# Conv, attention and recurrence in one kernel: attention's token parts formed two batches ahead, token-first products moved behind the transposes, conv's stacking copies cut in two by channel

## The chip, the cores and the metric

The kernel runs on one core of a Trainium2 chip. A core has TensorE (matrix products into PSUM, which the code uses as eight banks of 128 x 512 float32), VectorE, ScalarE and GpSimd (elementwise work), and SyncE, whose queue here only issues DMA transfers. The engines run independently and are ordered by semaphores alone. The metric is the device time of one execution in microseconds (us), the median of several runs.

## The reference

The input x is (32, 64, 32, 32): 32 batches, 64 channels, 1024 tokens. Three layers follow one another, each added to its input.

```python
# 1. conv (x group-normed first): u = x.reshape(B, 64, 1024)
h = einsum('bdl,de->ble', u, W_enc) + b_enc            # 512 channels
y = causal_conv(h, K)   # 32 taps per channel, by FFT  # K from dt, A, C
y = gelu(y + D * h)
g = y @ W_glu + b_glu;  g = g[..., :512] * sigmoid(g[..., 512:])
out = layernorm(h + g) @ W_dec + b_dec
# 2. attention on tokens, 8 heads of 16, 32 landmarks
q, k, v = split(layernorm(x) @ w_qkv)
a1 = softmax(q @ k_l.T); a2 = softmax(q_l @ k_l.T); a3 = softmax(q_l @ k.T)
out = a1 @ pinv(a2) @ (a3 @ v) + depthwise_conv(v, 33 taps)
out = x + out @ w_out + b_out
# 3. recurrence: y_t = sigmoid(BatchNorm(W x)_t + y_(t-1) @ V.T), 1024 steps
```

## The kernel before

**Stages.** They follow one another: preparation (to some 140 us), conv (to some 2370 us), token norm, landmarks and pseudo-inverse (to some 2900 us), attention (to some 3690 us), the norms of the third layer, and the recurrence (to the end). The change touches conv and attention.

**Conv.** The work is cut in 64 jobs: 16 groups of two batches, four chunks of 128 channels each. `step(g, j, ...)` is called on every engine for b = 4g + j, and each engine's queue holds its part of the step in the order written there; a loop runs eight steps a turn. Within one step different jobs are in different phases: the gated product (L475 to L477, f16, in a high and a low part) of job b, the Toeplitz product of job b + 4, the encoding (L451, L452) of job b + 5. The path of a job is: encoding, ScalarE's output into `zs` (L560, `z_out`), VectorE's 32x32 block transposes into `zw` (L699, `to_blocks`), SyncE's copies of `zw` into `zz` (`stack`, L431 and L432), the Toeplitz products (L468), ScalarE's gelu (L566) back into the same `zw`, VectorE's transposes into `y` (L706), the high and low part (L571, L710).

`stack(job)` issues eight copies: for each of four blocks of 32 partitions one into the lower 32 rows and one, shifted by a column, into the upper 32 rows of a 64-row block of `zz`, each over all 2112 columns. A column belongs to one of 32 channels (66 columns each), so columns 0 to 1055 are channels 0 to 15. `toeplitz(job, c, kk)` handles channels 8 kk to 8 kk + 7 into PSUM bank `R[kk % 2]`; the four calls lie at four places of TensorE's step. Group kk = 0 waits until all eight copies have landed. From kk = 2 on a group waits for the gelu that empties its bank, kk - 2. The gelu of a job writes over the columns of `zw` that the copies read; it need not wait for them, since kk = 0 has.

SyncE's order in a step is: the input loads (L400 in every fourth step, L412 in another), the copy of `zs` into `z` (L419, behind a wait for `z_sb` and `sv`), then `stack(b + 5)`. ScalarE's `z_out` waits for that copy (`z_copied`) before it writes the half of `zs` again. `hold` is a wait of TensorE with a count behind it.

**Attention.** Batch p = 2 bb + h + 1 handles batch bb of half h. I call those with h = 0 even and those with h = 1 odd, after the loop's names. `xs[:, h, :]` holds the tokens of a batch as an f16 high part (64 partitions, written by ScalarE's `high`, L1479) and an f16 low part in the other 64 (VectorE's `low`, L1606, which reads the high part). TensorE's order is: scores `sim3` (L1320) of the first four heads, `sim1` (L1331, L1332), the back part of the batch before (L1341, L1354, L1363), the residual (L1373, L1374), in even batches `output` (L1407, L1409), transposes of the first exponential (L1383, `transpose3`), `sim3` of the other four heads, the first weighted sum (L1394), then `front` of the next batch: G (L1418), v (L1425, L1426) and v token-first, `vt` (L1432, L1433); then the second transposes (L1383) and the second weighted sum (L1394).

ScalarE's order near the end of a batch is: copies of the first transposes (L1506, `columns3`), the second exponential (L1486, `exp3`), the copies of G (L1512), v (L1518) and vt (L1523), the copies of the second transposes (L1506), `high` of the batch after next. VectorE's is: the transposition of the residual (L1698), in odd batches a sum of `sim1` (L1642) and `low` of the next batch, the maximum of `sim3` (L1613) for `exp3`, sums and the first weighted output (L1664), the low part of G (L1620), the transposition of v into blocks (L1626, `blocks`), the second weighted output (L1664). In even batches `low` stands ahead of `output` (L1674).

The banks of a batch are handed out by the list `USES` (L1227): use k takes bank k modulo 8, and an engine's count of emptied banks follows the list's order. `filled` waits for TensorE to have finished a use, `emptied` for the reader to have emptied it.

## Time and profile before

| | us |
|---|---|
| median of 3 runs | 4515.04 (4513.81 to 4515.71) |
| the profiled execution | 4486.09 |
| its span, first to last instruction | 4484.5 |
| TensorE busy in the span | 3494.7 (78%) |
| VectorE busy | 2432.5 (54%) |
| ScalarE busy | 1709.4 (38%) |
| GpSimd busy | 546.2 (12%) |

Busy time is the time in which an engine worked on an instruction; issuing a DMA is not counted. A share is an average over stages that are bounded differently, so it has to be read stage by stage. The chain that ended last leads back through the recurrence only, which the change does not touch. The granted clock is TensorE's, as a share of 2.4 GHz; the mean over the span is 0.857.

### The profile page before, as it was taken

What the parts mean: (1) busy time and instruction counts of PE and PEld (TensorE: products, weight loads), DVE (VectorE), ACT (ScalarE), POOL (GpSimd) and SP (SyncE); (2) the same over time, 40 slices, a digit from 0 to 9 for tenths busy, and PEclk for the clock granted to TensorE, in tenths of its full rate; (3) what the DMA queues carried; (4) which work ended last, traced back from release to release, by engine and by line L of the source; (5) the groups of instructions that cost most, each with busy time, mean ns of one, the idle gap of its engine ahead of it and who ended that gap; (6) DMA issues with size and microseconds to landing.
All of it is one profiled execution on the core that took longest, in us unless ns stands there. A gap on an engine that the chain in (4) does not pass through costs nothing. (4 is left out here: it accounts for less than half of the span.)

```text
span 4484.5 us, 105873 instructions
## 1 busy us (share of the span) xinstructions
PE 3494.7 (78%) x42622; PEld 1953.1 (44%) x42622; DVE 2432.5 (54%) x3696; ACT 1709.4 (38%) x3362; POOL 546.2 (12%) x475
## 2 busy tenths in 40 slices
PE   0379999999999999999993655599899987455554
PEld 0234444444444444444441345466666653222322
DVE  6255656666656666656644743377777765221121
ACT  0234444444443444444433300045445544333332
POOL 0001111111111111111111100022222210000000
PEclk9689999999999999999996756699999999555555
DMA  6554454444444444444504200000000000000000
GB/s 118 101 125 102 101 123 102 112 116 102 114 109 102 114 113 102 118 105 104 123 20 106 52 4 5 9 10 9 9 9 14 9 10 0 1 19 0 19 19 19
DMA packets 95127, 285.57 MB, mean 64 GB/s; under 512 B 34603, under 2 KB 42931, under 8 KB 74259
## 3 DMA queue, kind: packets, MB, share of 16 engines
q1 hardware_dynamic: 91347, 269.04, 25.4%
q0 software_dynamic: 3392, 10.89, 1.0%
q8 instruction: 301, 4.93, 0.5%
q14 instruction: 87, 0.71, 0.1%
HBM read 49.02 MB, written 25.37 MB: 17 GB/s over the span
## 5 line engine op out<-in xcount | busy, mean ns | idle before, releaser
L475 PE MATMUL ps<-conv_hi,cw_glu_hi 128*128 128x512 f16 x2048 | 782.7, 382 | 22.7 <-issue 21.4
L477 PE MATMUL ps<-conv_hi,cw_glu_lo 128*128 128x512 f16 x2048 | 780.8, 381 | 8.7 <-issue 8.7
L476 PE MATMUL ps<-conv_lo,cw_glu_hi 128*128 128x512 f16 x2048 | 780.6, 381 | 0.0
L1906 PE MATMUL ps<-rn_yx,fw_vw 128*32 128x32 f32 x4096 | 331.4, 252 | 315.7 <-ACT rn_yx L1917 313.5
L468 PE MATMUL ps<-conv_zz,cw_toep 64*32 64x64 f32 x16384 | 299.4, 221 | 137.6 <-DMA conv_zz<-conv_zw 106.2
L1906 PEld LDWEIGHTS ps<-rn_yx,fw_vw 128*32 128x32 f32 x4096 | 193.5, 141 | 453.7 <-ACT rn_yx L1917 451.3
L706 DVE STREAM_TRANSPOSE conv_y<-conv_zw 128x512 f32<-128x512 f32 x256 | 159.4, 680 | 422.4 <-ACT conv_zw L566 421.9
L468 PEld LDWEIGHTS ps<-conv_zz,cw_toep 64*32 64x32 f32 x16384 | 256.6, 109 | 270.2 <-issue 270.2
L1917 ACT ACTIVATE rn_yx<-ps 64x32 f32<-64x32 f32 x1024 | 194.6, 190 | 427.2 <-PE ps L1906 427.0
L566 ACT ACTIVATE conv_zw<-ps 128x512 f32<-128x512 f32 x256 | 151.2, 597 | 517.8 <-PE ps L468 517.8
L476 PEld LDWEIGHTS ps<-conv_lo,cw_glu_hi 128*128 128x128 f16 x2048 | 201.3, 98 | 285.6 <-issue 90.6
L475 PEld LDWEIGHTS ps<-conv_hi,cw_glu_hi 128*128 128x128 f16 x2048 | 200.6, 98 | 275.6 <-issue 63.1
L576 ACT ACTIVATE conv_th<-ps,cw_bglu 128x512 f32<-128x512 f32 x256 | 174.9, 683 | 353.8 <-PE ps L477 353.6
L477 PEld LDWEIGHTS ps<-conv_hi,cw_glu_lo 128*128 128x128 f16 x2048 | 201.2, 98 | 244.9 <-issue 5.4
L1925 DVE TENSOR_SCALAR rn_yx<-fw_xn 64x512 f32 (+1 forms) x64 | 37.9, 592 | 483.9 <-PE ps L1906 483.4
L504 PE MATMUL ps<-conv_sv,cw_wc 128*128 128x512 f32 x512 | 269.2, 607 | 3.5 <-DVE conv_sv L726 3.5
L717 DVE TENSOR_SCALAR conv_th<-conv_th 128x512 f32<-128x512 f32 x256 | 106.7, 417 | 288.7 <-ACT conv_th L576 288.6
L699 DVE STREAM_TRANSPOSE conv_zw<-conv_zs 128x512 f32<-128x512 f32 x256 | 256.2, 1121 | 0.8 <-DVE conv_y L706 0.7
L710 DVE SCALAR_TENSOR_TENSOR conv_lo<-conv_y,conv_hi 128x512 f16<-128x512 f32 x256 | 229.0, 937 | 47.5 <-ACT conv_hi L571 47.4
L582 ACT ACTIVATE conv_sq<-conv_sv 128x512 f32<-128x512 f32 x256 | 160.8, 628 | 235.2 <-DVE conv_sv L726 235.2
L662 POOL TENSOR_TENSOR conv_qs<-conv_sq 128x512 f32<-128x512 f32 x64 | 109.5, 1711 | 1082.0 <-ACT conv_sq L582 1082.0
L1584 POOL TENSOR_TENSOR at_e<-at_e,at_sm 128x512 f32<-128x512 f32 x128 | 159.3, 1250 | 578.3 <-DVE at_sm L1643 578.3
(336 smaller groups left out, 5651.9 us busy)
## 6 DMA issues: line engine op xcount, KB each, us to landing
conv_zz<-conv_zw SPq DMA_DIRECT2D x256, 264.0 KB, 5.1
conv_zz<-conv_zw SPq DMA_DIRECT2D x256, 263.9 KB, 5.3
conv_z<-conv_zs SPq DMA_DIRECT2D x64, 1024.0 KB, 6.6
conv_xio<-in_x_dram SPq DMA_DIRECT2D x64, 256.0 KB, 5.1
prep_xall<-in_x_dram SPq DMA_DIRECT2D x8, 1024.0 KB, 28.1
conv_tokens<-conv_xio POOLq DMA_DIRECT2D x32, 256.0 KB, 2.9
aw_x<-conv_tokens SPq DMA_DIRECT2D x8, 1024.0 KB, 22.6
attn_residual<-tn_res SPq DMA_DIRECT2D x32, 256.0 KB, 3.1
```

The source lines that it names most:

```text
L468: mm = pe.matmul(out, w.toep[C * r:C * r + C, 2 * c + q, ch, :], zz[C * r:C * r + C, q, ch, :, 1:], start=True, stop=True)
L475: pe.matmul(o, w.glu_hi[:, k, col], cell(t.hi, par, k, j), start=(k == 0), stop=False)
L476: pe.matmul(o, w.glu_hi[:, k, col], cell(t.lo, par, k, j), start=False, stop=False)
L477: return pe.matmul(o, w.glu_lo[:, k, col], cell(t.hi, par, k, j), start=False, stop=(k == CH - 1))
L504: pe.matmul(D[0], w.wc[:, m, :], t.sv[:, m % 2, :], start=(m == 0), stop=(m == CH - 1)).then_inc(s.dec, 1)
L576: act.activation(t.th[:, m % 2, :], G[2 * (m % 2) + 1], ACT.Tanh, scale=0.5 / SC, bias=w.bglu[:, CH + m:CH + m + 1]).then_inc(s.th, 1)
L582: act.activation(t.sq[:, m % 2, :], t.sv[:, m % 2, :], ACT.Square).then_inc(s.sq, 1)
L699: dve.transpose(zw[:, :, n // 2, 1 + 16 * (n % 2):17 + 16 * (n % 2)].rearrange("p i k -> p k i"), t.zs[:, c % 2, n, :].rearrange("p (k l) ...
L706: dve.transpose(t.y[:, n, :], zo[:, 16 * n:16 * n + 16, :].rearrange("p k i -> p (k i)")).then_inc(s.yt, 1)
L710: dve.scalar_tensor_tensor(out=cell(t.lo, par, c, n), in0=t.y[:, n, :], scalar=YSC, in1=cell(t.hi, par, c, n), op0=ALU.mult, op1=ALU.subtr ...
L1906: mm = pe.matmul(ps[k:k + Q, n % 8, 0:B], f.vw[:, k:k + Q], t.yx[:, n, :], start=True, stop=True)
L1917: act.activation(t.yx[0:C, (n + 1) % NCH, :], ps[0:C, n % 8, 0:B], ACT.Sigmoid).then_inc(s.y, 1)
```

## The change

In conv, `stack` issues sixteen copies instead of eight, first those of columns 0 to 1055, then those of the rest, with a semaphore for each half. Group kk = 0 waits for the first half, kk = 2 for the second. The first gelu of a job (L566, on ScalarE) and SyncE's copy of `zs` into `z` (L419) now wait for the second half. In attention, `USES` has the second transposes ahead of `vt`, the `vt` part of `front` becomes `tokens_first` and stands behind the second transposes on TensorE and behind their copies on ScalarE. `high` moves from the end of a batch to a place ahead of the second exponential, behind a wait for the second scores; `low` moves behind `blocks` and now forms what the batch after next needs.

```diff
@@ conv, SyncE
                     if high:
                         c, to = (j - 1) % 4, par if j == 0 else 1 - par
+                        sp.wait_ge(stacked[1], (b + 5 if nxt else b + 4) * 16 * 8)
+                        sp.sem_inc(s.sp_passed, 1)
                         sp.wait_ge(s.z_sb, (b + 4) * KK)
...
-                    for r in range(2):
-                        for q in range(2):
-                            src = t.zw[Q * (2 * r + q):Q * (2 * r + q) + Q, :]
-                            sp.dma_start(t.zz[C * r:C * r + Q, q, :], src).then_inc(s.stack, 16)
-                            sp.dma_start(t.zz[C * r + Q:C * r + C, q, 1:COLS], src[:, 0:COLS - 1]).then_inc(s.stack, 16)
+                    for u in range(2):
+                        lo, hi = COLS // 2 * u, COLS // 2 * (u + 1)
+                        first = max(lo, 1)
+                        for r in range(2):
+                            for q in range(2):
+                                src = t.zw[Q * (2 * r + q):Q * (2 * r + q) + Q, :]
+                                sp.dma_start(t.zz[C * r:C * r + Q, q, lo:hi], src[:, lo:hi]).then_inc(stacked[u], 16)
+                                sp.dma_start(t.zz[C * r + Q:C * r + C, q, first:hi], src[:, first - 1:hi - 1]).then_inc(stacked[u], 16)
@@ conv, TensorE
-                    if kk == 0:
-                        hold(pe, s.passed, s.stack, (job + 1) * 16 * 8)
+                    if kk % 2 == 0:
+                        hold(pe, s.passed, stacked[kk // 2], (job + 1) * 16 * 8)
@@ conv, ScalarE, gelu
                     if kk == 0:
                         reached(act, s.yt, job * KK)
+                        act.wait_ge(stacked[1], (job + 1) * 16 * 8)
@@ attention, the list of banks
-        ("v", "a"), ("v", "a"), ("vt", "a"), ("vt", "a"), ("e3t", "a"), ("e3t", "a"), ("av", "v"), ("-", "-")]
+        ("v", "a"), ("v", "a"), ("e3t", "a"), ("e3t", "a"), ("vt", "a"), ("vt", "a"), ("av", "v"), ("-", "-")]
@@ attention, TensorE: front keeps G and v; the rest of its body is tokens_first
                     transpose3(p, 1, kind)
+                    if kind != "last":
+                        tokens_first(p, 1 - h, kind)
                     weighted(p, h, 1, kind)
@@ attention, ScalarE
                     columns3(p, 0, kind)
+                    if kind != "last" and (not isinstance(bb, int) or bb < HB - 1):
+                        filled(act, p, use("sim3", 3))
+                        high(bb + 1, h)
                     exp3(p, 1, kind)
                     if kind != "last":
                         front(p, 1 - h, kind)
                     columns3(p, 1, kind)
-                    if kind != "last" and (not isinstance(bb, int) or bb < HB - 1):
-                        high(bb + 1, h)
+                    if kind != "last":
+                        tokens_first(p, 1 - h, kind)
@@ attention, VectorE
-                    dve.wait_ge(s.xhi, p + 1)
+                    dve.wait_ge(s.xhi, p)
...
                         softmax1(p, h, 1, link)
-                        low(p, bb, 1)
                         output(p, bb - 1, kind)
...
                         softmax1(p, h, 1, link)
-                        if kind != "last":
-                            low(p, bb if h == 0 else bb + 1, 1 - h)
...
                         blocks(p)
+                    if kind != "last" and (not isinstance(bb, int) or bb < HB - 1):
+                        low(p + 2, bb + 1, h)
                     weighted(p, 1, link, kind)
```

Ahead of the first batch, `low(0, 0, 0)` becomes `low(1, 0, 0)`, `low(2, 0, 1)` follows `blocks(0)`, and `tokens_first(0, 0, "front")` follows `front(0, 0, "front")` on TensorE and ScalarE.

## Rows read from the trace of the kernel before

**Rows 1.** Windows, conv's loop: length, busy (count) by engine, clock, DMA share, GB/s
```profile
300.00:2200.00 1900.00, 1809.88 (x21070) 891.01 (x21069) 1181.01 (x1604) 845.40 (x1307) 269.86 (x199) 0.99 0.45 109
```

**Rows 2.** Waits of L468 on TensorE from 290 to 2260 us: total, times
```profile
  DMA conv_zz<-conv_zw: 32.1, 42
```

**Rows 3.** Order in time, one conv step: start us, length us, engine, line
```profile
1260.31 0.56 SPq L431 DMA_DIRECT2D conv_zz<-conv_zw  x1
...
1267.46 1.28 SPq L432 DMA_DIRECT2D conv_zz<-conv_zw  x1
...
1273.66 1.11 PE L468 MATMUL ps<-conv_zz,cw_toep 64*32 64x64 f32 x64 [0.42 <-DMA conv_zz<-conv_zw]
1274.82 0.60 ACT L566 ACTIVATE conv_zw<-ps 128x512 f32<-128x512 f32 x1 [0.85 <-PE ps L468]
...
1279.49 1.10 PE L468 MATMUL ps<-conv_zz,cw_toep 64*32 64x64 f32 x64
...
1285.76 1.26 ACT L560 ACTIVATE conv_zs<-ps,cw_benc 128x512 f32<-128x512 f32 x2 [0.60 <-PE ps L452]
```

**Rows 4.** The page's DMA issues: count, size, median us to landing
```profile
conv_z<-conv_zs SPq DMA_DIRECT2D x64, 1024.0 KB, 6.6
```

**Rows 5.** Order in time, the second and the fifth job of conv
```profile
185.08 5.90 PE L468 MATMUL ps<-conv_zz,cw_toep 64*32 64x64 f32 x256 [17.83 <-DMA conv_zz<-conv_zw]
191.62 2.79 ACT L560 ACTIVATE conv_zs<-ps,cw_benc 128x512 f32<-128x512 f32 x4
...
268.28 1.93 PE L468 MATMUL ps<-conv_zz,cw_toep 64*32 64x64 f32 x64 [6.17 <-DMA conv_zz<-conv_zw]
```

**Rows 6.** Order in time, the end of an odd batch of attention
```profile
3287.95 0.38 PE L1320 MATMUL ps<-at_xs,at_glo 128*128 128x512 f16 x1
3288.84 1.28 DVE L1606 SCALAR_TENSOR_TENSOR at_xs<-aw_x,aw_lnb,at_xs 64x1024 f16<-64x1024 f16 x1
3290.15 1.22 DVE L1613 TENSOR_REDUCE at_m<-ps 128x1 f32<-128x1024 f32 x1
3291.61 0.38 PE L1426 MATMUL ps<-at_xs,aw_wv_lo 128*128 128x512 f16 x1
3291.66 1.11 ACT L1486 ACTIVATE at_e<-ps,at_b 128x1024 f32<-128x1024 f32 x1 [3.50 <-DVE at_b L1614]
3292.99 1.09 PE L1383 MATMUL ps<-aw_ident,at_e 128*128 128x128 f32 x8
3294.19 1.10 ACT L1523 ACTIVATE at_vt<-ps 128x512 f32<-128x512 f32 x2
3294.35 2.08 DVE L1626 STREAM_TRANSPOSE at_vb<-at_v 128x1056 f32<-128x1056 f32 x1
3295.14 1.12 ACT L1506 ACTIVATE at_e3t<-ps 128x512 f32<-128x512 f32 x2
3296.32 2.00 PE L1394 MATMUL ps<-at_vt,at_e3t 128*128 128x64 f32 x16 [2.25 <-ACT at_e3t L1506]
```

**Rows 7.** Order in time, the end of an even batch
```profile
3275.07 2.00 PE L1394 MATMUL ps<-at_vt,at_e3t 128*128 128x64 f32 x16 [0.99 <-ACT at_e3t L1506]
3277.10 0.28 DVE L1664 SCALAR_TENSOR_TENSOR at_avb<-ps,at_r,aw_pairmask 128x64 f32<-128x64 f32 x1 [1.91 <-PE ps L1394]
```

**Rows 8.** Windows in attention: two undisturbed intervals, 13 pairs, a slow stretch
```profile
3270.36:3290.04 19.68, 18.28 (x130) 13.69 (x130) 15.76 (x28) 11.89 (x22) 5.45 (x6) 1.00 0.01 3
3290.04:3317.19 27.15, 24.07 (x155) 15.28 (x154) 21.07 (x36) 13.08 (x23) 7.28 (x7) 1.00 0.07 16
2995.23:3625.18 629.95, 573.32 (x3643) 390.91 (x3642) 482.34 (x807) 324.38 (x572) 160.91 (x157) 0.96 0.04 11
3248.00:3254.00 6.00, 6.00 (x26) 4.20 (x26) 2.48 (x5) 0.94 (x2) 0.00 (x0) 0.50 0.00 0
```

**Rows 9.** L1606 and L1479, each line's own entry: ns min/median/max
```profile
L1606 DVE SCALAR_TENSOR_TENSOR at_xs<-aw_x,aw_lnb,at_xs x32: 1278/1283/2174, 2902.9 to 3645.6; 64x1024 f16<-64x1024 f16 x28, 64x1024 f16<-64x1024 f32 x4
L1479 ACT ACTIVATE at_xs<-aw_x,aw_lnb x32: 1142/1146/1161, 2901.7 to 3632.3; 64x1024 f16 x28, 64x1024 f16<-64x1024 f32 x4
```

More of the change, by code:

```diff
@@ L368, in conv @@
         s = sems(nc, ctx, "conv", "xin0 xin1 xo0 xo1 zc0 zc1 st0 st1 u nl z_ps z_sb xt tp_ps gelu yt hi lo glu th gl sv sq pool "
-                                  "stack dec vps dout var ln rstd ml fin passed sp_passed")
+                                  "stk0 stk1 dec vps dout var ln rstd ml fin passed sp_passed")
+        stacked = (s.stk0, s.stk1)
         x_in, xo_in, z_copied, stored = (s.xin0, s.xin1), (s.xo0, s.xo1), (s.zc0, s.zc1), (s.st0, s.st1)
@@ L1426, in front, with tokens_first @@
                         pe.matmul(o, a.wv_lo[:, :], x, start=False, stop=True).then_inc(s.ps, count(kind, k, "p"))
+                def tokens_first(p, h, kind):
                     for e in range(2):
@@ L1464, in _ @@
                 front(0, 0, "front")
+                tokens_first(0, 0, "front")
                 batch(0, 0, "first")
@@ L1519, in front, with tokens_first @@
                                        scale=1.0 / SC).then_inc(s.aa, count(kind, k, "a"))
+                def tokens_first(p, h, kind):
                     for e in range(2):
@@ L1553, in _ @@
                 front(0, 0, "front")
+                tokens_first(0, 0, "front")
                 high(0, 1)
@@ L1713, in _ @@
                 dve.wait_ge(s.edge, 1)
-                low(0, 0, 0)
+                low(1, 0, 0)
                 front(0, "front")
                 blocks(0)
+                low(2, 0, 1)
                 batch(0, 0, "first")
```

## The prediction

> **What bounds the kernel now.** I read the profile's page first, then the busy time by stage, then, inside the two stages that the change touches, the waits of one line at a time and the order in time. In the conv stage TensorE is busy 1809.88 of 1900 us at a granted clock of 0.99, while VectorE has 1181 and ScalarE 845 [rows 1]: TensorE sets the pace, so only time in which TensorE stands still is to be had. In the loop and its ends the Toeplitz products stood waiting for the stacking copies 42 times, 32.1 us together [rows 2]. In attention, over 13 pairs of batches (629.95 us, 48.46 us a pair) TensorE is busy 573 us at a clock of 0.96 [rows 8]; there the waits sit in front of the second weighted sum of each batch, behind ScalarE [rows 6, 7]. The span is 4484.5 us and the execution took 4486.09; the median of the runs shown, 4515.04, is 28.95 us above. I make the sum against the profiled execution and take the difference over to the median unchanged.
>
> **Conv, the copies in two halves.** One step of the loop, read in time [rows 3]: SyncE issues the first copy at 1260.31 and the eighth at 1267.46; the first costs it 0.56 us, the eighth 1.28. The first channel group (kk 0) starts at 1273.66 after 0.42 us of waiting for the copies, so the whole transfer takes T = 13.3 us from its first issue. The first issues are cheap and the later ones cost what the transfer behind them lets through: 1.3 us for 264 KB. Half a copy should thus cost SyncE about 0.65 us; sixteen are 10.5 us instead of 8.4, and the last byte lands as now, give or take 0.5. The first half of the channels lands some 5 us before T. Group kk 2, which alone needs the second half, starts 5.83 us after kk 0 (1279.49 against 1273.66), so with the old wait gone (0.8 us on average) it still comes over 4 us behind T. All 32.1 us go; bounds 0 and 32.1, and I take 32, as nothing else was late at kk 0.
>
> Each added wait, and who stands behind it. TensorE's second one (kk 2) is covered by those 4 us. ScalarE's wait before the first gelu of a job is for T; that gelu ran at 1274.82, 1.16 us behind T, and comes at most 0.8 earlier on average (32.1/42): 0.4 us of cover, and beyond it the next group that needs gelu 0's bank is kk 2, which has 4 us. SyncE now waits for T before the copy of z; on its queue behind it stand only that copy and, a step later, the next stacking. The z copy lands 6.6 us after issue [rows 4], 1280.3 in this step, and the ScalarE output that overwrites its source starts at 1285.76: 5.5 us of cover. The input loads are ahead of the wait and come some 2 us later, with half a step before them. Cost of the waits: 0, at worst 0.4 us in each of 59 steps, 24 us.
>
> The Trainium skill, "DMA: Bandwidth & Descriptors", section "Anatomy of one DMA", puts some 2 us of fixed cost on every DMA, which speaks against cutting them up. If these fixed parts stood one behind the other, its formula 2.0 us + bytes/436 GB/s would give 8 x 2.6 = 21 us for the eight; the whole transfer took 13.3 [rows 3], so they overlap here.
>
> **Conv, the first five jobs.** Nothing else covers the transfer there: in the second job the four groups start at 185.08 and take 5.90, 1.48 each; the next outputs (L560) start at 191.62, 6.54 behind T [rows 5]. Afterwards two groups lie under the transfer, gelu 0 starts at T (0.6), kk 2 and kk 3 follow (1.48 each) and the last gelu ends near T + 4.5: 2.0 us earlier. But for three of the four jobs that output must also wait for the z copy, which now is issued only at T and lands 5 to 6.6 us later: of the 2.0 there stay 0 to 1.5, I take 0.7. The fifth job waited 6.17 us with other products behind it and gains the 5 us by which the first half is earlier. Sum 2 + 3 x 0.7 + 5 = 9; bounds 3 and 15.
>
> **Attention, the odd batch** [rows 6]. The chain to the second weighted sum is: VectorE forms the low part (L1606, 1.28 at 3288.84) although both score products it blocks were issued by 3287.95; then the maximum (L1613, 3290.15), the exponential (L1486, 3291.66), then on ScalarE the copies of G, of v, of v token-first (L1523, 1.10, start 3294.19), of the transposes (L1506, 3295.14, 1.12), and the weighted sum at 3296.32 after 2.25 us of idle TensorE. The low part leaves this place: 1.28 earlier from the maximum on. The token-first copies go behind the transposes' copies: 3295.14 - 3294.19 = 0.95. What is late next: the transposes (L1383). They started at 3292.99 when the exponential and its read-out had ended, and so could at 3291.7; but TensorE's v product (L1426) ends at 3291.99. From there they take 1.09 and end at 3293.1; ScalarE, with the v copies done at 3294.19 - 1.28 = 3292.9, turns to them at once and ends 1.12 later, 3294.1. The token-first products, which lay between 3291.99 and 3292.99 and so take 1.0 at most, end at 3294.1 too, and there the weighted sum starts. So 2.2 us less, and an idle time of at most 0.3. 15 such batches: 33 us.
>
> **The even batch** [rows 7]. There the low part was not on this chain (VectorE waits for the output product behind it). Only the 0.95 of the token-first copies goes; the idle 0.99 before the sum at 3275.07 becomes 0.1. 16 x 0.9 = 14 us.
>
> **What the moved parts cost where they go.** The high part (ScalarE, 1.15 [rows 9]) moves in front of the second exponential, where ScalarE stood idle 3.50 us [rows 6]; it needs the scores to be out (3288.2) and ends at 3289.4, the exponential comes at 3290.4. The low part moves behind the block transposes (L1626, 3294.35 + 2.08, afterwards 1.28 earlier, ends 3295.2) and ends at 3296.4; the product that VectorE waited for anyway ends at 3296.2. In the even batch VectorE was idle 1.91 us there [rows 7] and the product comes 0.9 earlier: 1.01 is left for 1.28, 0.3 us late, hidden before the next maximum by the score products in between. VectorE is busy 15.8 of 19.7 us in the one interval and 21.1 of 27.2 in the other [rows 8], so after the gain it is still not the bound. Cost 0; at worst 0.5 us a batch, 15 us.
>
> The low part took 1.28 at its median but 2.17 at most [rows 9]. The Trainium skill, "SBUF — State Buffer", section "Who interferes with whom", says that a VectorE instruction with two SBUF inputs contends with a GpSimd one that reads SBUF, the later one blocking; by that rule the long ones met GpSimd's scaling, and in the new place nothing of GpSimd's scaling is left to meet.
>
> **The clock.** The undisturbed pair is 19.68 + 27.15 = 46.83 us at clock 1.00 in both intervals; the mean pair is 48.46 at 0.96 [rows 8]. The 1.63 us between them is TensorE running at its lower level, 1.2 instead of 2.4 GHz, behind the 2.25 us idle of an odd batch (from 3248 to 3254 the granted clock is 0.50), and the long low parts. The even batch's 0.99 us idle behind the same transposes is followed by an interval at 1.00. Afterwards the odd one idles 0.3 at most. 13 x 1.63 = 21 us; bounds 0 and 21, I take all of it.
>
> **Sum.** 32 + 9 + 33 + 14 + 21 = 109 us: 4486.09 becomes 4377, and 4515.04 becomes 4406, 2.4% faster.
>
> **Rivals.** (1) The clock still falls in attention, since the products are only regrouped: for it, that transposes and a remainder of idle time still stand together; against it, the even batch. 109 - 21 = 88: 4427. (2) VectorE or ScalarE becomes attention's bound: the low part is late behind the block transposes and each batch gives back 1 us through the maximum and the exponential. 109 - 31 = 78, and with 21 of the clock gone with it 57: 4458. For it, VectorE's long unbroken runs; against it, 3.9 us of its idle time in 19.7. (3) Slower: the issue cost on SyncE is per copy and not per byte. Sixteen at 1.3 are 20.8 us and the second half lands 12 us later than T; ScalarE's first gelu waits for it, then kk 2: 12 + 0.6 - 4 - 1.2 = 7.4 us a step, 59 steps, 437 us, less 77 of the rest: 4875. By the same rule the sign turns once the second half is some 6.5 us behind T (1.9 us a step against 109). Against it, the first issue costs 0.56. (4) The halves wait for the same landing, since the copies interleave and all land at the end, and only attention gains: 68: 4447. Against it, an issue costs what the transfer ahead lets through [rows 3], so they are served in turn.
>
> **Chances.** Forecast 0.66, rival 1 0.15, rival 2 0.08, rival 3 0.04, rival 4 0.05, none of these and no change 0.02. What a measurement of this kernel can tell from no change is about 0.2%, 9 us. Faster 0.93, same 0.02, slower 0.05. The forecast's own range is 4390 to 4425 by the bounds of the small terms; to leave out no more than 2 in 10 it reaches over rival 1 and most of 4: 4388 to 4450.
>
> **What would show it.** In the changed profile: the stacking line has about twice the issues, near 0.6 us each; the wait of the Toeplitz line for the copies is near 0 in the loop and the first five waits shrink by about 5 us each; the z copy is issued some 5 us later. In attention the weighted sum's wait for the transposes' copies is 0.1 to 0.3 instead of 0.99 and 2.25, the pair is near 43.7 us and the granted clock there is 1.00 nearly throughout. Wrong it is if the outputs L560 wait for the z copy in the loop, if gelu 0 waits for a copy by more than 1 us, if VectorE's low part is what the next maximum waits for, or if the clock still falls once a pair.

## The result, and the profile after

The changed kernel takes 4286.24 us (median of 4 runs, 4282.64 to 4286.89) where the kernel before takes 4514.43 (4507.33 to 4515.71): the ratio is 0.950, with a 95% interval of 0.948 to 0.951, some 228 us less. 4406 had been predicted, with a range of 4388 to 4450. The direction came as forecast and so, nearly, did the attention part as a whole. The conv part brought three times what was forecast.

The profiled execution after took 4286.8 us. Its span is 4285.2, where the span before is 4484.5, so the two traces explain 199.3 us; the other 29 are the distance of the profiled execution before from its own median, which the kernel after doesn't have. I divide the 199.3 at places that both traces have:

| stretch | before | after | difference |
|---|---|---|---|
| start of the span to the first LayerNorm sum of conv (L509, after L515) | 297.61 | 283.85 | -13.8 |
| from there to the last such sum | 2064.4 | 1948.6 | -115.8 |
| to the first G product of attention (L1418, after L1425) | 540.2 | 541.4 | +1.1 |
| the 32 G products, first to last | 752.2 | 681.1 | -71.1 |
| to the end of the span | 830.1 | 830.3 | +0.3 |

The loop of conv first. These are windows from the first to the last of its LayerNorm sums: the stretch, its length, busy us (instructions) of TensorE, its weight loads, VectorE, ScalarE and GpSimd, then the granted clock, the DMA share and GB/s. Before:

```profile
297.61:2362.00 2064.39, 1969.87 (x22211) 964.77 (x22209) 1252.70 (x1707) 901.37 (x1392) 295.73 (x219) 0.99 0.43 105
```

and after, with the 1900 us that answer to [rows 1] below it:

```profile
283.85:2232.42 1948.57, 1944.21 (x22211) 956.33 (x22209) 1257.67 (x1707) 900.47 (x1393) 297.20 (x219) 1.00 0.43 111
...
300.00:2200.00 1900.00, 1898.41 (x21787) 934.79 (x21786) 1242.53 (x1683) 887.08 (x1371) 289.61 (x213) 1.00 0.44 113
```

The same 22211 products lie in both stretches. TensorE's idle time falls from 94.5 us (2064.39 - 1969.87) to 4.4, which is 90.1, and its busy time by 25.7: together the 115.8. A turn of eight steps took 266 to 269 us before and takes 251.2 after, every step 31.4. The 25.7 has two parts. Before, the loop has eight stretches of some 3.4 us at half clock, in which a product that otherwise takes 0.38 us takes 0.63; eight times 1.7 are 13.6 us, and after there is no such stretch. The other 12 are, by my estimate, tails: gated products start every 0.21 us and last 0.38, so that they overlap, and each of 86 standstills (40 + 32 + 7 + 7 in the waits below) shows one uncovered end of some 0.17 us as busy. That would make 14.6, so the estimate is of the right size and no closer.

What ended the idle time stands in TensorE's waits: releaser, us in total, times, longest. From 300 to 2200 us before:

```profile
PE ps L468 <- DMA conv_zz<-conv_zw: 31.5, 40, 1.6
PE ps L468 <- issue: 28.3, 32, 3.2
PE ps L475 <- issue: 21.4, 7, 3.4
PE ps L477 <- issue: 8.7, 7, 1.4
```

and in the same stretch after:

```profile
PE ps L510 <- DVE conv_sv L733: 1.6, 2, 1.4
```

The first of the four lines is the one that the prediction worked with [rows 2]. The other three, 58.4 us, are "issue": time in which TensorE waited for nothing that the profile shows. They went too, and the prediction had no word for them.

Now one step after, in order of time (start, length, engine, line, operation), as in [rows 3]:

```profile
934.20 0.56 SPq L437 DMA_DIRECT2D conv_zz<-conv_zw  x1
...
943.70 0.59 SPq L438 DMA_DIRECT2D conv_zz<-conv_zw  x1
...
947.05 1.11 PE L474 MATMUL ps<-conv_zz,cw_toep 64*32 64x64 f32 x64
947.61 0.51 SPq L422 DMA_DIRECT2D conv_z<-conv_zs  x1
948.32 0.60 ACT L573 ACTIVATE conv_zw<-ps 128x512 f32<-128x512 f32 x1 [0.47 <-PE ps L474]
...
952.87 1.10 PE L474 MATMUL ps<-conv_zz,cw_toep 64*32 64x64 f32 x64
...
959.14 1.27 ACT L566 ACTIVATE conv_zs<-ps,cw_benc 128x512 f32<-128x512 f32 x2 [0.60 <-PE ps L458]
```

The sixteen issues take 10.1 us at some 0.59 each; group 0 starts without a wait; the z copy is issued at 947.61, that is 13.4 us behind the first copy (T, the landing of the whole stack, as was forecast); gelu 0 waits for TensorE and not for a copy in this step; and the encoding's output isn't held by the z copy. The copies and the z copy on the page (count, KB each, median us to landing; [rows 4] has the z copy before):

```profile
conv_zz<-conv_zw SPq DMA_DIRECT2D x768, 132.0 KB, 2.4
conv_z<-conv_zs SPq DMA_DIRECT2D x64, 1024.0 KB, 5.0
```

Attention after, windows as in [rows 8]: 13 pairs of batches, then an even interval and an odd one.

```profile
2884.57:3454.90 570.33, 547.64 (x3642) 378.54 (x3642) 480.16 (x807) 325.83 (x572) 138.23 (x156) 1.00 0.05 12
...
3148.00:3166.75 18.75, 18.28 (x130) 13.78 (x130) 17.12 (x30) 12.07 (x22) 5.34 (x6) 1.00 0.02 3
3166.75:3191.91 25.16, 23.84 (x154) 15.33 (x154) 19.83 (x34) 13.09 (x23) 5.29 (x6) 1.00 0.08 19
```

A pair is 570.33 / 13 = 43.9 us, at a clock of 1.00 over all thirteen.

### The profile page after: what moved, and what is told of

Read it like the earlier page. It is cut to its first block and busy times, and to the rows that moved or that the text cites. A ratio compares the mean times of both kernels' runs of the same rounds, so it can differ in the third digit from the quotient of the medians.

```text
span 4285.2 us, 106668 instructions
## 1 busy us (share of the span) xinstructions
PE 3439.2 (80%) x42622; PEld 1931.6 (45%) x42622; DVE 2433.5 (57%) x3696; ACT 1711.6 (40%) x3362; POOL 521.8 (12%) x475
## 5 line engine op out<-in xcount | busy, mean ns | idle before, releaser
L573 ACT ACTIVATE conv_zw<-ps 128x512 f32<-128x512 f32 x256 | 150.4, 596 | 372.9 <-PE ps L474 301.1
L1604 POOL TENSOR_TENSOR at_e<-at_e,at_sm 128x512 f32<-128x512 f32 x128 | 133.5, 1048 | 532.1 <-DVE at_sm L1663 532.1
```

## What the "issue" gaps are

One gap of the loop before, in TensorE's order of time:

```profile
969.83 1.11 PE L468 MATMUL ps<-conv_zz,cw_toep 64*32 64x64 f32 x64 [0.80 <-DMA conv_zz<-conv_zw]
970.86 1.13 PE L504 MATMUL ps<-conv_sv,cw_wc 128*128 128x512 f32 x2
971.92 1.11 PE L468 MATMUL ps<-conv_zz,cw_toep 64*32 64x64 f32 x64
976.01 0.38 PE L475 MATMUL ps<-conv_hi,cw_glu_hi 128*128 128x512 f16 x1 [2.98 <-issue]
```

The gated product L475 has its operands; what it lacks is itself. The DMA queues of the profile show why. The queue of kind "instruction" (q8) moved 191 packets of 16 KB in the 63 steps of the loop, some three a step. Of the windows 970 to 973 and 973 to 974 the queue view says (packets, MB, share of the 16 DMA engines):

```profile
q1 hardware_dynamic: 152, 0.97, 101.6%
...
q1 hardware_dynamic: 42, 0.21, 51.1%
q8 instruction: 1, 0.02, 6.8%
```

In the first window the data queue has all engines and q8 nothing; the code arrives at 973 to 974, and TensorE goes on at 976.0, having run out of what it held at 973.0.

When the code was asked for is seen in the wait itself. `hold` is a wait followed by a count, `pe.sem_inc(passed, 1)` (L103), and this count is an instruction of TensorE's sequencer: the trace has its time. Of each step the first pair of these events belongs to the wait for the stacking copies. Line L103 in the window 969 to 970 before (engine, operation, count, duration, first and last start):

```profile
L103 PEldq EVENT_SEMAPHORE  x2: 51/51/51, 969.5 to 969.7; - x2
```

and in the window 942 to 943.5 after:

```profile
L103 PEldq EVENT_SEMAPHORE  x2: 51/51/51, 942.8 to 943.0; - x2
```

Before, the sequencer passes the wait at 969.5 and the product runs at 969.83: 0.3 us of lead. After, it passes at 942.8 and the product runs at 947.05: 4.3 us of lead. This is not the moment at which the first half lands: its last copy was issued at 938.61 and landed 2.5 us later, so the wait was already over when the sequencer reached it. The changed kernel's sequencer isn't stopped there at all, and it gets no further ahead of group 0 than some 4.3 us (3.3 to 4.4 over the loop). The next code load comes behind this passage in both, at 973 to 974 before (above), at 944 to 945 after:

```profile
q1 hardware_dynamic: 68, 0.19, 87.0%
q8 instruction: 1, 0.02, 8.1%
```

So the theory that I arrived at: the wait at group 0 stops TensorE's sequencer and with it the request for the code behind; as long as the wait is for all copies, the sequencer passes it only 0.3 to 1.3 us before the engine arrives there, and whatever the load then takes beyond the products at hand is idle time. The Trainium skill, "Advanced Engine Details and Errata", section "Sequencer and Instruction Queues", describes a sequencer that reads instructions and pushes them into a queue ahead of the engine; that is the lead seen here, 4.3 us against 0.3. When I began the experiments this was theory A (S in the later expectations); B (later L) was that long packets of the copies keep the code load waiting; C (later Z) that the z copy does, which before is issued ahead of T.

## The experiments

Each kernel is the kernel before with what is said, unless another is named, and each ratio is against the kernel before. "A turn" is eight steps of conv's loop, mean of seven turns.

### The conv part and the attention part alone

conv_only has the change's conv and the old attention, attn_only the reverse.

> Conv's part of the change alone (attention as before). Both theories below need it as their base. The changed kernel's conv loop ran every step in 31.4 us where it had been 33.4 on average, and its start was 13.8 us shorter; if the two parts do not touch each other, this one is worth 116 + 14 = 130 us, so some 4385 us against 4514. If part of the gain needed attention's half (it can not by place, only by the alignment of the clock), it is under 120.

> Attention's part of the change alone (conv as before). The 32 fronts of attention lay 752.2 us apart before (first to last) and 681.1 after: 71 us, so about 4443 us. The predicted sum of its steps was 68: 33 odd, 14 even, 21 clock. The loop of conv must show its old gaps.

Measured: conv_only 4359.44 us, ratio 0.9704 (0.9676 to 0.9732), 136 us less where 130 were expected; attn_only 4414.53, ratio 0.9821 (0.9796 to 0.9847), 81 less where 71 were. In the traces conv_only has the conv of the changed kernel to within 1 us (loop 1948.9 against 1948.6, first sum at 282.83 against 283.85), and attn_only its attention (679.5 against 681.1). The product of the ratios is 0.953 against the measured 0.950: the parts are independent within the intervals, and the surprise is in conv.

### The cut alone

cut_only issues the half copies, but TensorE waits for all sixteen at group 0 with one semaphore; the z copy stays ahead of T.

```diff
-                        hold(pe, s.passed, s.stack, (job + 1) * 16 * 8)
+                        hold(pe, s.passed, s.stack, (job + 1) * 16 * 16)
```

> Only the cutting: sixteen copies of half the columns, but the first Toeplitz group waits for all sixteen, and the copy of z and the first gelu wait for nothing new. Theory A (TensorE's instruction stream runs ahead of the array; the wait at kk 0 stops it, so the code behind it is loaded only once the wait is over, and the load is then exposed as issue gaps of up to 3 us): the wait stays, so the gaps stay; loop waits for the copies of about 30 us and issue gaps of about 58 us on TensorE, time 4500 to 4520. Theory B (long packets of the copies hold up the load of instructions, and packets of half the length let it through): the issue gaps go (58 us and the clock falls behind them), the wait for the copies stays: about 4445.

Measured 4449.06 (two runs), ratio 0.9902 (0.9871 to 0.9933), 46 us less; a turn 262.0. Theory A had said no gain. The time is near B's 4445, but B counted from the first median (some 70 us less), and the trace isn't B's, which had all issue gaps gone and the waits for the copies left as they were. TensorE's waits from 300 to 2150 us:

```profile
PE ps L471 <- issue: 22.0, 17, 2.5
PE ps L478 <- issue: 18.2, 7, 3.8
PE ps L471 <- DMA conv_zz<-conv_zw: 15.9, 18, 1.5
PE ps L480 <- issue: 4.5, 6, 1.7
```

Short copies leave 44.7 of the 58 us of issue gaps. B alone falls; so does A in its strict form, since half of the waits for the copies and a quarter of the gaps went. The edit also moves something that it doesn't name: sixteen issues take longer than eight, and the z copy comes some 1 to 2 us later in its step (table below), so this run alone doesn't say which of the two, length or z copy, brought the gain.

### Group 0 later

late_kk0 moves the call `toeplitz(job, j, 0)` one call of TensorE's order back, behind the decoding product of the same step.

```diff
-                    if nxt:
-                        toeplitz(job, j, 0)
                     if glu:
                         decode(b, 0)
                     if nxt:
+                        toeplitz(job, j, 0)
                         toeplitz(job, j, 1)
```

> The kernel before with the first Toeplitz group moved behind the decoding product of the same step (1.02 us of TensorE work), eight whole copies, nothing else. The copies have then mostly landed when it comes: the waits of under 1 us go and those of 1.5 us shrink to 0.5. Theory A: with the wait go the issue gaps behind it; the steps fall from 33.4 us to near 31.5, time about 4410 to 4430. Theory B: packets are as long as before, the issue gaps of 58 us stay; only some 25 us of waiting go: about 4490.

Measured 4483.35, ratio 0.9969 (0.9949 to 0.9989); a turn 266.3. The waits for the copies went down by 20.5 us, and the issue gaps grew by 27, to 85.0, of which the largest stand here (300 to 2150 us):

```profile
PE ps L468 <- issue: 42.0, 22, 4.0
PE ps L475 <- issue: 29.4, 7, 4.4
...
PE ps L468 <- DMA conv_zz<-conv_zw: 9.4, 8, 1.4
```

A had forecast that the gaps go with the waits (4410 to 4430), B some 4490; A's forecast failed, and what follows was read from the trace afterwards. Moving the product doesn't move T, and the sequencer, which is ahead, is stopped until T as before. The later the group, the fewer products are left behind the wait for the time of the load. In one step the sequencer passes at 962.3, group 0 follows at 962.61, the load is at 966 to 967, and L475 stands 4.27 us. Before, TensorE ran on for 3.2 us from the start of group 0 until it stood (969.83 to 973.03: group 0, decoding, group 1); here it is 2.0 us (962.61 to 964.62: group 0 and group 1), which is less by the decoding product that now comes ahead.

### The wait put back, and the z copy moved, one at a time

both_at_kk0 is conv_only with one thing undone: TensorE waits for both halves at group 0. z_behind is the kernel before with one thing added, SyncE's wait for the whole stack ahead of the z copy. z_free is conv_only without that wait.

```diff
# both_at_kk0, against conv_only
-                    if kk % 2 == 0:
-                        hold(pe, s.passed, stacked[kk // 2], (job + 1) * 16 * 8)
+                    if kk == 0:
+                        for u in range(2):
+                            hold(pe, s.passed, stacked[u], (job + 1) * 16 * 8)
# z_behind, against before
+                        sp.wait_ge(s.stack, (b + 5 if nxt else b + 4) * 16 * 8)
+                        sp.sem_inc(s.sp_passed, 1)
```

> The changed conv with one thing put back: TensorE again waits for both halves of the stacking copies at channel group 0. The half copies, SyncE's wait before the z copy and ScalarE's wait stay; attention is the old one. In the kernel with the conv part alone TensorE showed no gap in the loop; in the one with cut copies and the old single wait it showed 44.7 us of issue gaps and 14.4 us of waits for the copies. Theory S (the wait at group 0 stops TensorE's sequencer until T, so the code behind it is loaded too late, whatever else moves): gaps as there, some 45 us, ratio near 0.990. Theory Z (the load is late because the z copy, issued before T, stands ahead of it on the DMA engines): with the z copy behind T the issue gaps go, under 10 us, about 15 us of waits for the copies stay: 15 to 25 us above the conv part alone, ratio 0.974 to 0.977. Theory L (the long packets of the whole copies hold the load up): as Z here.

> The kernel before with one addition: SyncE waits until the whole stack has landed before it issues the z copy. Whole copies, one wait at group 0. Theory S: the 58 us of issue gaps stay, ratio 0.998 to 1.002. Theory L: they stay as well. Theory Z: the issue gaps and the half-clock stretches behind them (14 us) go, the waits for the copies (30 us) stay or shrink a little: 70 us less, ratio 0.982 to 0.986.

> The conv part alone, but without SyncE's new wait: the z copy is issued right behind the stacking copies as before, some 3 us ahead of T. Theory S: the sequencer is past group 0 well before T, so nothing changes against the conv part alone, ratio near 0.970. Theory Z: the z copy again stands ahead of code loads, the second one of the step above all (it comes some 4 us behind group 0): gaps of 20 us or more return, ratio 0.975 or above. Theory L: as S.

| kernel | copies | group 0 waits for | z copy | ratio (95%) | a turn | waits for copies, issue gaps (300 to 2150 us) |
|---|---|---|---|---|---|---|
| before | whole | all | ahead of T | 1 | 267.3 | 29.9, 58.0 |
| z_behind | whole | all | at T | 0.9866 (0.9835 to 0.9897) | 259.8 | 26.8, 21.7 |
| cut_only | halves | all | ahead of T | 0.9902 (0.9871 to 0.9933) | 262.0 | 15.9, 44.7 |
| both_at_kk0 | halves | all | at T | 0.9843 (0.9823 to 0.9863) | 258.4 | 27.7, 16.1 |
| z_free | halves | first half | ahead of T | 0.9700 (0.9676 to 0.9723) | 251.8 | 0, 2.2 |
| conv_only | halves | first half | at T | 0.9704 (0.9676 to 0.9732) | 251.3 | 0, 0.2 |

None of S, Z and L fits alone. Two of S's forecasts failed here: both_at_kk0 was to keep some 45 us of gaps and has 16.1, z_behind was to bring nothing and brings 56 us. Z came near in z_behind and failed in the other two: the gaps of both_at_kk0 were to be under 10, and z_free was to lose what it keeps. The place of the wait is the larger cause: with halves it costs 10.2 us a turn where the z copy is ahead of T (cut_only against z_free) and 7.1 where it is at T (both_at_kk0 against conv_only), in time some 60 us (0.970 to 0.984). Without the stop the z copy's place hardly matters, 251.8 against 251.3. Under the stop it is worth 7.5 us a turn with whole copies, where it takes 36 of the 58 us of gaps away, and 3.6 with halves. The length of the copies by itself, with the z copy at T in both, is worth 1.4 (z_behind against both_at_kk0). So long gaps come mostly where two things meet: the sequencer stopped until T, and at T a data queue filled by z; mostly, as z_behind still has one of 2.7 us. The loads of the seven or eight steps from 940 to 1210 us show it, in us behind the first stacking issue. The passages are L103's events, a load is the start of its packet; of each step the first one behind the passage is taken, and one step a turn, where a load lies just ahead, is left out. Group 0 runs 12.3 to 13.7 behind the first issue, in some steps of the last two kernels 10.5.

```
                 passage of the wait   first code load     z copy issued
before           12.5 to 13.2          14.5 to 16.8        8.6 to 11.0
late_kk0         12.5 to 13.2          14.3 to 16.9        8.6 to 11.1
cut_only         12.0 to 12.2          14.2 to 16.8        10.3 to 11.9
z_behind         12.4 to 12.9          13.8 to 15.1        12.6 to 13.1
both_at_kk0      11.9 to 12.3          13.3 to 14.4        12.2 to 12.6
three_quarters   9.8 to 10.0           11.3 to 11.8        14.4 to 15.0
after            7.2 to 8.6            8.9 to 11.7         12.2 to 13.3
```

Under the stop and with the z copy behind T the load follows the passage by 1.3 to 2.6 us; with it ahead of T by 1.3 to 4.8, most in the steps that load inputs as well. A gap follows where the load is later than TensorE's stock of products, the 3.2 us behind group 0 before and the 2.0 in late_kk0.

### A stop that ends a little earlier than T

three_quarters is conv_only with a cut at three quarters of the columns, so that group 0 waits for 75% of the transfer.

```diff
-                        lo, hi = COLS // 2 * u, COLS // 2 * (u + 1)
+                        lo, hi = (0, COLS * 3 // 4) if u == 0 else (COLS * 3 // 4, COLS)
```

> The conv part alone, cut unevenly: the first part of each copy is three quarters of the columns, the second one quarter; TensorE waits for the first part at channel group 0 and for the second at group 2. So the stop of its sequencer ends later than with halves but earlier than T. With halves the first code load of a step came 8.2 to 11.2 us behind the first stacking issue and TensorE had no gap; with one wait for everything it came 12.5 to 14.4 us behind it and a turn of 8 steps took 7.2 us longer. Theory S (the load follows the release of the stop by 1 to 2 us, and TensorE has work queued until some 16 us behind the first issue): load at 11 to 12.5, no gap, a turn at 251.2 to 252.5, ratio near 0.970. Rival (the gap grows in proportion to how late the release is): half of 7.2 us a turn, 28 us in the loop, ratio near 0.976.

Measured 4401.03, ratio 0.9757 (0.9734 to 0.9779), which by itself is the rival's figure. The trace puts the loop between the two forecasts and nearer to the theory: 1960.7 us against 1948.9, where the rival had 28 us more; a turn 252.9, just above the theory's 252.5; loads at 11.3 to 11.8 behind the first issue, where the theory had 11 to 12.5; and in place of no gap there are

```profile
PE ps L474 <- issue: 7.7, 12, 1.3
```

Of the 43 us of spans against conv_only (4399.9 and 4356.9), 11.8 lie in the loop and 10.6 in the first jobs, where a larger first part lands later; 12.7 lie in the unchanged attention (766.9 against 754.2, the clock of that stage) and the other 7.9 in stages without a change. So the ratio doesn't tell the two apart; the loop does, by one trace. There a passage 9.8 to 10.0 us behind the first issue, mostly some 3 us ahead of group 0, is nearly as good as the 4.3 us of a sequencer that isn't stopped.

### Is SyncE's wait needed?

after_z_free is the changed kernel without the wait ahead of the z copy.

> The changed kernel, both parts, without SyncE's wait ahead of the z copy. In the conv part alone that wait made no difference (0.9704 with it, 0.9700 without). Theory S: here too, 4286 us, ratio 0.949 to 0.951. Rival (the wait pays in the first jobs or in the input steps, hidden before by the spread of the runs): 5 us or more longer, ratio 0.951 or above.

Measured 4295.07 (4292.11 to 4296.95), ratio 0.9522 (0.9502 to 0.9542); the changed kernel has 0.9496 (0.948 to 0.9512). The loop is 1953.3 us against 1948.6, with 3.0 us of issue gaps against none. That is the rival's figure (0.951 or above). The intervals touch, but the runs lie 5 us apart at the least and the trace has the place for it: the wait is worth some 5 us. No version here beats the changed kernel.

### Attention in two parts

tf_only moves only v token-first behind the second transposes, hl_only only the high and low parts.

> Attention with v token-first moved behind the second transposes, the high and low parts where they were; conv as before. By the steps of the prediction each of 31 batches loses the 0.95 us of the token-first copies from its chain: 29 us; the idle time before the odd batch's second weighted sum goes from 2.25 to 1.3 us, and whether the clock still falls behind it (21 us) is open: 29 to 50 us less, ratio 0.989 to 0.9935, the wait before the even batch's second sum 0.1. Rival (the chain is set by the low part and the maximum in the odd batch, and the transposes can't start earlier for it): only the even batches gain, 14 us, ratio near 0.997.

> Attention with the high and low parts formed two batches ahead, v token-first where it was; conv as before. The whole attention change took 72.7 us out of the 32 fronts (752.2 to 679.5) and the token-first part alone 57.9 (to 694.3). Theory P (the prediction's terms): each of 15 odd batches loses the 1.28 us of the low part, 19 us, and as the idle time before its second weighted sum goes from 2.25 to about 1.0, which the even batches show without a half-clock stretch, the 21 us of the clock go too: 40 us, fronts near 712, ratio 0.990 to 0.993. Rival Q (the parts are worth what the other leaves, since the half-clock stretches are already gone with the token-first part): 15 us, fronts near 737, ratio 0.996 to 0.998.

```diff
# tf_only, TensorE's part (ScalarE's is alike, and USES as in the change)
                     transpose3(p, 1, kind)
+                    if kind != "last":
+                        tokens_first(p, 1 - h, kind)
                     weighted(p, h, 1, kind)
# hl_only, VectorE's part (ScalarE's high moves ahead of exp3)
+                    if kind != "last" and (not isinstance(bb, int) or bb < HB - 1):
+                        low(p + 2, bb + 1, h)
                     weighted(p, 1, link, kind)
```

| kernel | ratio (95%) | 32 G products, first to last | a pair at full clock |
|---|---|---|---|
| before | 1 | 752.2 | 46.83 |
| tf_only | 0.9879 (0.9857 to 0.9901) | 694.3 | 26.17 + 18.70 = 44.87 |
| hl_only | 0.9888 (0.9865 to 0.9911) | 711.2 | 25.65 + 19.67 = 45.32 |
| both (attn_only) | 0.9821 (0.9796 to 0.9847) | 679.5 | 25.17 + 18.73 = 43.90 |

The rival of tf_only (only even batches gain) falls: its odd and its even interval are each 0.98 us shorter. The rival of hl_only falls too: 711.2 is the 712 that the prediction's terms gave, though not by their way, as those had the clock at full and hl_only still falls to half clock often. At full clock the parts are worth 1.96 and 1.51 us a pair, 3.47 together, and 2.93 when both are there. Over the whole stretch they sum to more than both give (57.9 + 41.0 = 98.9 against 72.7). A part of that is the half-clock stretches, which can go but once: before, there are 16 of them with 75 us in these 752, in hl_only 13 with 48, in tf_only and attn_only one with 3.4. So the token-first part alone cures the clock, and the high and low parts alone do so in part. hl_only also goes against an argument of the prediction, that 0.99 us of idle time behind the transposes leaves the clock alone: it stands 0.99 us in even and 1.08 in odd batches there, and about every second pair the clock falls some 2 us behind each. In tf_only it stands 0.45 at most, and the clock doesn't fall from 3000 to 3500 us.

## Why the prediction was wrong

**Conv's loop, 32 us: this step failed.** Its own term was right, 31.5 of the waits for the copies are gone and none came in their place. What it left out stood in its own rows: TensorE was busy 1809.88 of 1900 us [rows 1], 90 us idle, and the waits of L468 for the copies made 32 of them [rows 2]. The sentence "nothing else was late at kk 0" was never held against the other 58, and the bounds of the term, 0 and 32.1, left no room for them. They were the issue gaps, 58.4 us, which hung on the same wait: with the sequencer 4.3 us ahead instead of 0.3 they all went. And with the gaps went the eight stretches at half clock, 13.6 us; the clock was priced in attention only, the 0.99 of [rows 1] read as full. With the tails the loop gave 58.4 + 25.7 = 84 us more than forecast, of the 90 by which the two traces differ more than forecast. The cause of the gaps is shown by single edits (both_at_kk0, z_behind) and by the times of passage and load; that a half-clock stretch comes from a gap is read from their order only: each of the eight starts between 0.6 us before and 1.4 us behind the end of an issue gap of 2.9 to 3.5 us, and six other gaps of 2.7 to 3.0 us have none. One such stretch, in order of time:

```profile
442.72 0.58 PE L475 MATMUL ps<-conv_hi,cw_glu_hi 128*128 128x512 f16 x1 [3.17 <-issue]
443.10 0.63 PE L476 MATMUL ps<-conv_lo,cw_glu_hi 128*128 128x512 f16 x1
...
445.62 0.38 PE L476 MATMUL ps<-conv_lo,cw_glu_hi 128*128 128x512 f16 x1
```

3.2 us of idle time, then products of 0.63 us, then 0.38 again; both_at_kk0, whose gaps are at most 1.9 us, has no such stretch in these steps. It need not be an issue gap: z_behind has five, three of them at waits of 2.0 us for the copies.

**The first five jobs, 9 us: sized too small.** It was 13.8. The encoding outputs (L560) began at 165.12, 191.62, 218.85, 248.23 and 281.91 us before and at 164.68, 190.15, 214.70, 239.34 and 268.15 after, so the jobs brought 0.4, 1.0, 2.7, 4.7 and 4.9. The forecast had 2, three times 0.7 and 5. The second job does wait for the z copy, as it said:

```profile
190.15 2.08 ACT L566 ACTIVATE conv_zs<-ps,cw_benc 128x512 f32<-128x512 f32 x3 [0.84 <-DMA conv_z<-conv_zs]
```

It is the only one (0.8 us in all): in the third and fourth the output waits for the encoding's product and not for the z copy. The fourth had an issue gap of its own before, 2.85 us in front of its third channel group, which is gone.

**The waits that were added, 0 us: right for TensorE, wrong for ScalarE.** The second Toeplitz wait doesn't show, and the z copy is issued at T and lands in 5.0 us. But gelu 0 does wait for the copies in the loop, twice a turn, up to 2.0 us each; this is its line (L573) from 284 to 2240 us:

```profile
  DMA conv_zz<-conv_zw: 22.1, 16
```

More than 1 us of this was one of the prediction's own signs of being wrong. It cost nothing that can be seen: TensorE has no wait for gelu in the loop, and ScalarE isn't the bound. Rival 3 (issue cost per copy) is refuted: 0.59 us each, as the 0.65 had it. Rival 4 (the halves land together) too: the first half has landed 6.9 us behind the first issue, the second at 13.2 in the step shown. The 2 us of fixed cost a DMA, which the prediction set against cutting, do not add up here either: eight whole copies landed in 12.4 to 13.2 us, sixteen halves in 11.9 to 12.3 in most steps of both_at_kk0.

**The odd batch 33, the even 14, the clock 21: the mechanism right, the sizes off against each other.** 68 were forecast for attention, 71.1 came in the trace; a pair was to be near 43.7 and is 43.9; the clock is 1.00. At full clock an odd interval went from 27.15 to 25.16, 2.0 us where 2.2 were forecast, 30 us in 15; an even one from 19.68 to 18.75, the 0.9 of the forecast. What is left of the 71, some 27 us, is the clock's with the long low parts: more than the 21 that were also its upper bound, in part since that sum counted 13 pairs and there are 15 odd intervals. That the total came so near is luck in part. The waits of the second weighted sum for the transposes' copies, 2.25 and 0.99 before [rows 6, 7], are gone in this pair (the sum at 3151.73 waits for nothing), and what is left on this line is, over all batches,

```profile
ACT at_e3t L1519: 23.8, 57
```

against 120.2 us in 88 before. Alone, the high and low parts are worth 1.51 us a pair where 1.28 was taken, and the token-first part 0.98 a batch where 0.95 was; together they give less than their sum. Rival 1 (the clock still falls) and rival 2 (VectorE the bound) did not come. The low part at its new place takes 1277 to 1285 ns in all 32 batches, where it took up to 2174 [rows 9]. The trace agrees with the rule of the Trainium skill, "SBUF — State Buffer", section "Who interferes with whom", that the prediction weighed: the six that took 2.17 us all ran beside a scaling of GpSimd's (L1584) that took 1.05, and in the other meetings it was the scaling that took 2.0 to 2.1 while the low part kept its 1.28. After, the two never meet, and the scaling's mean goes from 1250 ns to 1048.

**From the trace to the median.** The prediction took over the 28.95 us between the profiled execution before and its median unchanged. After, the profiled execution is the median (4286.8 and 4286.24), and the 29 us went as well. The kernel before differs from run to run (4479.54 to 4506.43 in 13 runs beside the first experiments), the changed one lies within 4.3 us. How late a code load comes depends on what traffic it meets, which would make such a spread; this I didn't test.

## What to carry to other kernels

Add up the waits that you mean to remove and hold them against the engine's whole idle time in the same window; if most of it is "issue", look at the instruction queue and at the sequencer's own events before you price anything. A wait on TensorE that is released only when the engine gets there costs more than the wait: it takes the sequencer's lead, and the next code load is paid as far as it outlasts the products at hand. Let the first product of a group wait for the part that it needs, so that the sequencer is past the wait a few us early, and keep large copies from being issued just ahead of such a release.

## What the runs showed of the hardware that I had not expected

- TensorE's code comes in packets of 16 KB over the same DMA engines as the data, 301 of them in the changed kernel. In this loop that is some three a step of 31.4 us. With the z copy in the queue a load started up to 4.8 us behind the passage of the wait, with the z copy behind T 1.3 to 2.6.
- A sequencer that is stopped at a semaphore gives up its lead: 0.3 us against the 4.3 that it has where nothing stops it. Issue gaps of up to 3.4 us follow, and in late_kk0 of 4.4.
- Moving the waiting product later in the order won 20 us of waits and lost 27 in issue gaps (58.0 to 85.0 in late_kk0): the stop goes by the landing and not by the place.
- A standstill of TensorE of some 3 us can cost more than itself: in eight of the fourteen of 2.7 us or more in this loop the clock fell, and TensorE ran at half clock for 3.4 us, 1.7 us lost each. In z_behind it fell at three of 2.0 us.
